# A three-layer graph network on one core: releasing a gather slot by the next group's first product, and own-row rounds on a falling schedule

### What does this kernel compute?

```python
def gcn(x, src, dst, W, b):          # loops added, norm = dinv[src] * dinv[dst]
    xw = x @ W
    return segment_sum(norm[:, None] * xw[src], dst, N) + b

def sage(x, src, dst, Wl, Wr, b):
    mean = segment_sum(x[src], dst, N) / maximum(cnt, 1)[:, None]
    return mean @ Wl.T + x @ Wr.T + b

# N = 6250 nodes, 512 features, 100000 edges sorted by dst
# dst = 6250 * uniform ** 2: low node numbers have many edges, high ones few
x = layernorm(x + gcn(x, ...) + time_emb)
x = layernorm(x + sage(relu(sage(x, ...)), ...))
```

### What does the change do?

The one-column product that ended each window's sum (it signalled `sum_ready`) is left out: the group's second product signals it. A second window that ends in the same group still gets one. The one-column product behind the last window of a group (it signalled `slot_read[n]`) is left out too: slot n-1 is released by the first product of group n, and the waits of GpSimd, VectorE and ScalarE are counted anew. The own-row rounds are no longer one per half block: after half block i, 50 - 49 f^2 of them are to be done, with f = max(1 - (i + 1) / 60, 0), so 3 in the first half block, then 1 or 2, and fewer and fewer until half block 60.

```diff
+    ROUND_HALVES = 60
...
+        def free_again(n, L, uses):
+
+            return L * (NBLK + (n in (0, SLOTS - 1))) + 1 + uses
...
-                        pool.wait_ge(slot_read[n], blk + (fills(n, L) + 1))
+                        pool.wait_ge(slot_read[n], blk + free_again(n, L, 0))
...
-            link(v.tensor_scalar(rooted_w[:, 1:2], iota_s[:, 0:1], 1.0, float(T + 1), ALU.add, ALU.min))
+            link(v.tensor_scalar(rooted_f[:, :], iota_s[:, 0:1], -1.0 / ROUND_HALVES, 1.0 - 1.0 / ROUND_HALVES, ALU.mult,
+                                 ALU.add))
+            link(v.tensor_scalar(rooted_f[:, :], rooted_f[:, :], 0.0, None, ALU.max))
+            link(v.tensor_tensor(rooted_f[:, :], rooted_f[:, :], rooted_f[:, :], ALU.mult))
+            link(v.tensor_scalar(rooted_i[:, :], rooted_f[:, :], -float(T), float(T + 1), ALU.mult, ALU.add))
+            link(v.tensor_copy(rooted_w[:, 1:2], rooted_i[:, :]))
...
-                                   slot_read[(SLOTS - 1, HR - 1)[half]], b + (fills(1, L) + half + 1))
+                                   slot_read[(SLOTS - 1, HR - 1)[half]], b + free_again((SLOTS - 1, HR - 1)[half], L, half))
...
-                    act.wait_ge(slot_read[SLOTS - 1], b + (fills(1, L) + 2))
+                    act.wait_ge(slot_full[SLOTS - 1], b * (16 * CH) + 16 * CH * (fills(SLOTS - 1, L) + 1))
...
-            for n in range(SLOTS):
+            for n in range(SLOTS - 1):
                 pe.sem_inc(slot_read[n], 1)
...
             def window_end(L, n, w1):
                 win = w1 + WT * L
-                mm(sum_ps[:, 0:1], zeros[:, :], zeros[:, 0:1], start=False, stop=True,
-                   skip_group_check=True).then_inc(S["sum_ready"], 1)
...
-                add_rows(oh_next, n, True).then_inc(S["next_used"], 1)
+                add_chunk(oh_next, n, 0, True)
+                add_chunk(oh_next, n, 1, True).then_inc(S["next_used"], 1)
...
                     with pe.If(end > first):
-                        add_rows(oh[:, n, :, :], n, False)
+                        add_chunk(oh[:, n, :, :], n, 0, False).then_inc(slot_read[(n - 1) % SLOTS], 1)
+                        add_chunk(oh[:, n, :, :], n, 1, False).then_inc(S["sum_ready"], 1)
                         with pe.Fori(first & WIN_BITS, end) as w:
+                            with pe.If(w > first):
+                                after_sums().then_inc(S["sum_ready"], 1)
+                            pe.nop()
                             window_end(L, n, ...)
-                        mm(sum_ps[:, 0:1], zeros[:, :], zeros[:, 0:1], start=False, stop=False,
-                           skip_group_check=True).then_inc(slot_read[n], 1)
                     with pe.Else():
-                        add_rows(oh[:, n, :, :], n, False).then_inc(slot_read[n], 1)
+                        add_chunk(oh[:, n, :, :], n, 0, False).then_inc(slot_read[(n - 1) % SLOTS], 1)
+                        add_chunk(oh[:, n, :, :], n, 1, False)
...
                 group(NBLK, 0, ends[0], ends[1])
+                after_sums().then_inc(slot_read[0], 1)
```

More of the change, by code:

```diff
@@ L43, in gnn_resnorm @@
     NL = 3
+    ROUND_HALVES = 60
+    assert ROUND_HALVES < NW
     EC = -(-E // P)
@@ L136, in gnn_resnorm @@
         rooted_w = sb("rooted_w", [P, 2], fp32, mid)
+        rooted_f = sb("rooted_f", [P, 1], fp32, mid)
+        rooted_i = sb("rooted_i", [P, 1], i32, mid)
         half_last = sb("half_last", [P, 1], fp32, mid)
@@ L722, in groups @@
                         half_block(1 - half, bass.ds(b * (SLOTS * CH) + (half + 1) * HR * CH, HR * CH),
-                                   slot_read[(SLOTS - 1, HR - 1)[half]], b + (fills(1, L) + half + 1))
-                half_block(0, slice(0, HR * CH), slot_read[0], fills(0, L) + 1)
+                                   slot_read[(SLOTS - 1, HR - 1)[half]], b + free_again((SLOTS - 1, HR - 1)[half], L, half))
+                half_block(0, slice(0, HR * CH), slot_read[0], free_again(0, L, 0))
                 if L == 0:
@@ L866, in _ @@
                 each(act, ends[0], ends[1], lambda w1: window_end(L, w1))
-                act.wait_ge(slot_read[0], fills(0, L + 1) + 1)
+                act.wait_ge(slot_read[0], free_again(0, L + 1, 0))
                 next_indices(NBLK % 2, 1)
@@ L1008, in weigh, with add_chunk, after_sums @@
                     last.then_inc(S["prod_ready"], 1)
[L1010 to L1015, removed]
+            def add_chunk(of, n, j, fresh):
+                return mm(sum_ps[j * H:(j + 1) * H, :], of[:, j, :], raw[:, n, j, :], start=fresh, stop=False,
+                          skip_group_check=True)
+            def after_sums():
+                return mm(sum_ps[:, 0:1], zeros[:, :], zeros[:, 0:1], start=False, stop=False, skip_group_check=True)
             def by_weights(out_ps, xT, n, done):
```

### What did one profiled run look like?

One profiled execution on the slowest core, in us unless ns is written; L12 is line 12 of the kernel. 1 busy time (PEld: TensorE's weight loads), 2 busy tenths in 40 slices (PEclk: granted clock), 3 DMA queues, 4 the chain that ended last, 5 costly groups with the idle time before them and its releaser, 6 DMA issues.

```text
span 3333.9 us, 49595 instructions
## 1 busy us (share of the span) xinstructions
PE 2787.5 (84%) x10248; PEld 953.9 (29%) x10250; DVE 1071.1 (32%) x2318; ACT 493.6 (15%) x1044; POOL 2245.6 (67%) x2367
## 2 busy tenths in 40 slices
PE   7466777788899878899999889888789898888897
PEld 7211112222222223333333222223233333322222
DVE  8301123344455511122222333321123333333343
ACT  0200011111222200011111111110011111112222
POOL 1277777777777477777766777637777776577662
PEclk9768888999999989999999999998899999999999
DMA  5777777777777577788877777757777776677673
GB/s 192 261 210 209 209 218 220 220 221 226 226 228 225 157 231 231 229 250 247 247 218 228 233 241 238 215 194 229 227 228 236 236 221 201 182 218 228 202 212 114
DMA packets 255898, 729.72 MB, mean 219 GB/s; under 512 B 50026, under 2 KB 51596, under 8 KB 255842
## 3 DMA queue, kind: packets, MB, share of 16 engines
q0 software_dynamic: 187680, 615.14, 62.6%
q1 hardware_dynamic: 52528, 85.56, 7.1%
q10 hardware_dynamic: 15666, 28.72, 2.6%
HBM read 676.34 MB, written 53.71 MB: 219 GB/s over the span
## 4 chain that ended last, share of the span: by engine, by line
PE 58%; issue 14%; POOL 12%; DMA 6%; DVE 4%; DVEq 3%; ACT 2%; POOLq 0%; ACTq 0%; SPq 0%
PE sum_ps L1013 30%; POOL raw L433 12%; PE prod_ps L1005 12%; PE root_ps L1020 11%; DMA raw<-table,idx_ring 3%; PE aggT_ps L995 2%; DMA raw<-rows,idx_ring 2%; ACT half_sum L812 1%; PE root_ps L915 1%; PE selfT_ps L1034 1%; PE sum_ps L969 1%; DVEq L246 1%; DVE oh L707 1%; DVEq L234 1%; DVE X L631 1%
## 5 line engine op out<-in xcount | busy, mean ns | idle before, releaser
L433 POOL DMA_INDIRECT raw<-rows,idx_ring x1564 | 1486.9, 951 | 676.7 <-issue 561.3
L1013 PE MATMUL sum_ps<-raw,oh 128*64 128x512 f32 x4692 | 1243.1, 652 | 347.2 <-DMA raw<-table,idx_ring 154.5
L433 POOL DMA_INDIRECT raw<-table,idx_ring x782 | 748.4, 957 | 281.1 <-issue 264.0
L658 DVE TENSOR_TENSOR agg<-sum_ps,half_sum 64x512 f32<-64x512 f32 x294 | 200.9, 683 | 1291.8 <-ACT half_sum L812 1291.6
L1005 PE MATMUL prod_ps<-W,aggT 128*128 128x512 f32 x1176 | 604.1, 638 | 4.1 <-ACT aggT L802 2.3
L1013 PEld LDWEIGHTS sum_ps<-raw,oh 128*64 128x64 f32 x4692 | 295.7, 143 | 966.0 <-issue 950.9
L1020 PE MATMUL root_ps<-W,selfT 128*128 128x512 f32 x800 | 430.7, 688 | 132.5 <-issue 74.3
L812 ACT ACTIVATE half_sum<-sum_ps 64x512 f32<-64x512 f32 x294 | 174.4, 593 | 1083.8 <-PE sum_ps L969 1080.8
L1013 PE MATMUL sum_ps<-raw,oh_next 128*64 128x512 f32 x1176 | 318.7, 620 | 10.4 <-DVE agg L658 10.4
L707 DVE TENSOR_TENSOR oh<-iota_ps,dst_rel 128x640 f32<-128x640 f32 x237 | 194.5, 821 | 275.3 <-PE sum_ps L1013 220.4
L1020 PEld LDWEIGHTS root_ps<-W,selfT 128*128 128x128 f32 x800 | 166.3, 219 | 389.3 <-issue 386.0
(11 more groups left out here) (137 smaller groups left out, 1004.6 us busy)
## 6 DMA issues: line engine op xcount, KB each, us to landing
selfbuf<-rows ACTq DMA_DIRECT2D x103, 256.0 KB, 3.9
raw<-rows,idx_ring POOLq DMA_INDIRECT x1564, 3.7
rows<-X SPq DMA_DIRECT2D x49, 256.0 KB, 3.9
rows<-hbuf SPq DMA_DIRECT2D x49, 256.0 KB
X<-rows SPq DMA_DIRECT2D x49, 256.0 KB
raw<-table,idx_ring POOLq DMA_INDIRECT x782, 3.7
X<-in_x SPq DMA_DIRECT2D x6, 2048.0 KB
out<-X SPq DMA_DIRECT2D x48, 256.0 KB
```

Of the source, the lines that this page charges most:

```text
L433: nc.gpsimd.indirect_dma_start(out=raw[:, n, j, :], out_offset=None, in_=tables[L][:, :], in_offset=bass.IndirectOffsetOnAxis(ap=idx_ring[ ...
L658: v.tensor_tensor(agg[h * H:(h + 1) * H, :], sum_ps[0:H, :], half_sum[:, :], ALU.add).then_inc(S["agg_ready"], 1)
L1013: last = mm(sum_ps[j * H:(j + 1) * H, :], of[:, j, :], raw[:, n, j, :], start=fresh, stop=False, skip_group_check=True)
```

### How fast was the old version?

| | before |
|---|---|
| median of 3 executions | 3338.43 us (3333.23 to 3339.34) |
| profiled execution | 3335.64 us, span 3333.9 us |
| TensorE products busy | 2787.5 us (84%), 10248 |
| GpSimd busy | 2245.6 us (67%) |
| VectorE busy | 1071.1 us (32%) |
| ScalarE busy | 493.6 us (15%) |
| DMA | 729.72 MB, 219 GB/s over the span |
| chain that ended last | PE 58%, issue 14%, POOL 12%, DMA 6%, DVE 4% |
| one-column products L969, L1072 | 294 of each |

### Did it help?

The edit saved 2.4% of the run time.

| | before | after |
|---|---|---|
| median | 3338.29 us (4 runs, 3333.23 to 3339.34) | 3256.45 us (4 runs, 3249.74 to 3260.23) |
| ratio, 95% interval | | 0.9758 [0.9743, 0.9773] |
| profiled execution, span | 3335.64 us, 3333.9 us | 3249.74 us, 3248.0 us |
| TensorE products | 10248, 2787.5 us busy | 9664, 2715.4 us busy |
| GpSimd busy | 2245.6 us | 2240.1 us |

The account below looks back on a forecast made before the run. Layers two and three were taken as bound by GpSimd's gather first, by TensorE from about the middle. 50 us for the schedule plus 12 us for one-column products made 62 us less: 3276 us, 8 in 10 between 3235 and 3318.

Parts of the forecast that it names:

- 50 us for the schedule: Layers two and three: moving own-row rounds to earlier half blocks was counted as 50 us saved.
- 12 us for the one-column products: Layers two and three: removed products free 0.11 us each, two per window; 26 us at most, 12 counted.
- The gather sets the pace, 1.25 us per gather on GpSimd: Layers two and three are bound by the gather first, at 1.25 us each; layer one should hardly move.
- TensorE binds from the middle of layers two and three: From about the middle TensorE binds; stretches 1700:1900 and 2800:3000 lose 20 and 35 us against 1.25 us per gather.
- Ten rounds per layer moved, at 2.96 us each: About ten own-row rounds leave where TensorE binds: 30 us per layer, 60 us in layers two and three.
- The cap that I set beside it: GpSimd's idle time that is not issue in layers two and three, 115 us, caps the schedule's gain.
- The later release of a slot costs nothing: Releasing a slot later costs one product out of ten slots, counted as nothing.
- The way to slower: Early rounds in a row stall TensorE on loads and VectorE's addition: 96 us added, half hidden, about 3365 us; slower 0.06.

### Why was the prediction right, and which terms were mis-sized?

The forecast was 3276 us, 62 us less, in a range of 3235 to 3318; the kernel took 3256.45 us, 82 us less. The mechanism came out as forecast; both terms of the sum, 50 us for the schedule and 12 us for the one-column products, were too small: alone, the two parts gave 61 and 21 us.

The main cause: own-row rounds left half blocks in which TensorE had more to do than the gather of a half block takes, and went to ones in which it had less. With the schedule alone the kernel took 3279.8 us, 61 us less than before. Measured by the starts of the gathers, half blocks 24 to 56 of layers two and three were 77 us over GpSimd's pace before and under 4 us after the whole change. In 200 us of layer three (2800 to 3000) GpSimd started 132 gathers before and 157 after, of some 160 that its pace allows.

**The gather sets the pace, 1.25 us per gather on GpSimd.** Forecast from the early stretch of the profile; right. Gathering half of each row left the time unchanged (3259.7 us) and GpSimd at 952 ns per gather, while the DMA rate fell from 240 to 136 GB/s. The Trainium skill, in Perfetto Trace Analysis, section DMA Instruction — SWDGE (GPSIMD), says that the length shown for such an instruction is the time in which the descriptors are generated, not that in which data move. The runs agree: with the same number of rows, half of the bytes left the length as it was (951 and 952 ns).

**TensorE binds from the middle of layers two and three.** Right for half blocks 24 to 56 and again from 64 on. Worked out from rows, as an estimate: a half block costs TensorE about 4.6 us of sums (twenty products; twelve show 2.79 us) and about 1.5 us of its share of the gap at the block's start; each tile that ends in it adds 6.2 us (by start-to-start times of the timeline 3.8 us for the product with the weights, 1.9 us for the next window's sums, 0.5 us for the transposes), and there are about 0.016 h tiles at half block h, since the target nodes follow a square; each round adds 4.06 us. The gather of a half block takes 12.5 us. Near half block 50 the old schedule makes this 6.1 + 5.0 + 4.1 = 15.2 us, the new one 6.1 + 5.0 + 1.1 = 12.2 us. (Measured before, half blocks 40 to 48 took 14.2 us each in layer two and 15.7 us in layer three, where the estimate for 44 is 14.6.) At the very start the new one makes 6.1 + 1.6 x 4.06 = 12.6 us. So the falling curve over 60 half blocks lies close to 12.5 us as long as it has rounds to place, which is why it beats its neighbours on both sides: over 45 half blocks the kernel took 3293.9 us, over 77 it took 3305.8 us, and spread evenly over 60 it took 3360.8 us, more than before the change. Behind half block 60 no round is left to move, and the estimate rises to 13.0 us at 70 and 13.8 us at 78: there the changed kernel still loses 16 us in layer two and 24 us in layer three, most of what it has above GpSimd's pace.

**Ten rounds per layer moved, at 2.96 us each: the mis-sized term.** A whole round costs 4.06 us in most cases. The 2.96 came from a timeline that had been cut at 2900 us, in the middle of a round: its row showed four of eight products. Uncut, the same round of the kernel before reads:

```profile
2896.91 5.39 PE L1020 MATMUL root_ps<-W,selfT 128*128 128x512 f32 x8 [2.79 <-DVE X L631]
2902.14 0.60 PE L1034 MATMUL selfT_ps<-ident,selfbuf 128*128 128x128 f32 x4
```

It took 5.76 us to the next sums at 2902.67: about one round in four of the kernel before is as slow as this or nearly so (over 4.5 us for its eight products), and about one in seven after the change. The page could have told it: 800 products of that line are 100 rounds of eight. With 4.06 us the ten rounds of two layers are 81 us, not 60. I counted 50 of the 60; 61 of the 81 came. A round that leaves a half block saves only as much as that half block was over the pace, and half blocks 24 to 56 were over it by 77 us in all, of which 66 went with the schedule alone. The cap that I set beside it, 115 us of GpSimd's idle time that is not "issue", was no cap: that part fell by 22 us only and the "issue" part by 60, as the wait for a slot stood there.

**12 us for the one-column products.** Mis-sized too: without them, under the old schedule, the kernel took 21 us less (ratio 0.9937). I took 0.11 us for each, from one row, and 118 of the 294 windows. By the timelines, as medians where TensorE did not wait, the product behind eight sums frees 0.04 us (1.91 to 1.87 us until the product with the weights). The other one frees 0.21 us where no transposes stand ahead of it (1.12 to 0.91 us from the next window's sums to the next group's) and nothing where they do (1.60 us both times). In the kernel before these steps are 2892.45 to 2893.04 (0.59 us for the transposes and the product) and 2906.47 to 2907.59 (1.12 us):

```profile
2892.45 0.66 PE L995 MATMUL aggT_ps<-ident,agg 128*128 128x128 f32 x4
2892.94 0.17 PE L1072 MATMUL sum_ps<-zeros 128*128 128x1 bf16 x1
2893.04 1.08 PE L1013 MATMUL sum_ps<-raw,oh 128*64 128x512 f32 x4
...
2906.47 1.08 PE L1013 MATMUL sum_ps<-raw,oh_next 128*64 128x512 f32 x4
```

In the changed kernel, without the product, 2812.47 to 2813.06 (0.59 us again) and 2820.01 to 2820.92 (0.91 us):

```profile
2812.47 0.66 PE L1007 MATMUL aggT_ps<-ident,agg 128*128 128x128 f32 x4
2813.06 1.08 PE L1024 MATMUL sum_ps<-raw,oh 128*64 128x512 f32 x4
...
2820.01 1.08 PE L1024 MATMUL sum_ps<-raw,oh_next 128*64 128x512 f32 x4
2820.92 2.75 PE L1024 MATMUL sum_ps<-raw,oh 128*64 128x512 f32 x12
```

That makes about 0.15 us per window and not 0.22, so the price was too high and the number of windows too low: 21 us are worth about half of all 294. I counted only stretches of layers two and three where the gather waits. But at the end of every layer TensorE still has a full ring of slots and the densest window ends ahead of it, with no gather left: about half of this part's gain is there (with them gone under the old schedule, the gap between the gathers of layers two and three went from 43 to 39 us, the one at the end from 45 to 41). The products put back, one per window and then both, cost 12 and 26 us. Four of them in a row per window cost 29 us in all, 25 ns each over the run. The wait list of the changed kernel (us in total, times, longest) has a line that the kernel before had not:

```profile
PE prod_ps L1017 <- issue: 25.7, 69, 0.4
```

With the one-column product ahead of it put back, 15.2 us of this wait remain, so about 10 us of it stand where the product was. The rest came with the new code for a window's end; what in it causes the wait was not tried.

**The later release of a slot costs nothing.** Right within what can be measured: with both one-column products back and only the late release kept, the kernel took 56 us less than before; with the early release and the same schedule, 61 us less; their intervals overlap.

**The way to slower: rounds in a row that wait for their loads and for VectorE, 3 us each.** It is there, and too small. The start of layer two after the change:

```profile
1159.27 5.40 PE L1034 MATMUL root_ps<-W,selfT 128*128 128x512 f32 x8 [3.01 <-ACT selfT L820]
1166.35 0.66 PE L1048 MATMUL selfT_ps<-ident,selfbuf 128*128 128x128 f32 x4 [1.68 <-DMA selfbuf<-rows]
1167.69 3.70 PE L1034 MATMUL root_ps<-W,selfT 128*128 128x512 f32 x8 [0.69 <-ACT selfT L836]
1171.23 0.65 PE L1048 MATMUL selfT_ps<-ident,selfbuf 128*128 128x128 f32 x4
1172.56 3.70 PE L1034 MATMUL root_ps<-W,selfT 128*128 128x512 f32 x8 [0.69 <-ACT selfT L836]
```

A second round in a row waits 0.69 us for ScalarE's copy, at most some 2 us with the load, not 3; and it stands where the ring of ten slots takes it up. It would have had to be much more: GpSimd kept 161 gathers per 200 us from 1165 on. TensorE's waits for VectorE's own-row additions did not grow either: 55 us in the kernel before, 50 us after.

**What is left.** With three quarters of the rounds' products left out the kernel still took 3232.1 us, so placing the rounds better could give about 22 us, as an estimate. As much came from the start of the blocks: reading both kinds of counts with one load instead of two gave 3231.8 us, ratio 0.9689 [0.9676, 0.9703] to the kernel before, and brought layer two's gathers to 978 us, where 976 is the least. Layer three stays at 999 us. Its own-row additions take VectorE two instructions instead of one, and TensorE waits 40.9 us for them, but nearly all of that (39.9 us) lies before 2800 us, where the layer loses only some 6 us against GpSimd's pace; 16 of its 23 us are lost in the last 14 half blocks, which have no rounds. Why those cost layer three 16 us and layer two 1 us is not shown.

### What carries over to other kernels?

Where one engine gives a fixed pace and another has work that comes unevenly, write the second one's time for each step of the loop beside the pace, and lay the movable work so that the sum is flat; a curve that merely moves it, or spreads it evenly, can lose (3360.8 us against 3256.45 us here). Judge it by the count of the pacing engine's instructions per stretch, not by anyone's busy share. And read the length of a unit of work from a whole unit: a timeline cut at the edge of its window showed half of one.

### What did the runs show of the hardware that was not expected?

**Loading counts into TensorE's registers stalls its products.** The timeline of the changed kernel at a block's start:

```profile
1950.99 1.08 PE L1024 MATMUL sum_ps<-raw,oh_next 128*64 128x512 f32 x4
1956.36 3.68 PE L1024 MATMUL sum_ps<-raw,oh 128*64 128x512 f32 x8 [4.29 <-issue]
```

Loads with medians of 1.90 us (eleven counts) and 0.78 us (three) stand in such gaps. One load of fourteen took 1.98 us, and 78 loads fewer made the kernel 22 us faster and the gaps 23 us shorter in sum (198.5 to 175.8). The two medians do not fill the 4.29 us shown, and what the rest of it is stays open. The Trainium skill, in DMA: Bandwidth & Descriptors, section Latency and other measured facts, gives a floor of about 600 ns for a `tensor_load`. The trace's shortest, 549 ns for two values, is a little below it, and more values took longer: 784 ns for three, 1.90 us for eleven, 1.98 us for fourteen.

**Less work on TensorE lowered its clock.** With 600 products left out the granted clock in the first 200 us of layer two was 0.81 of full speed, against 0.96 after the change and 0.86 before it (mixes of the two levels, 1.2 and 2.4 GHz), and busy time fell by 163 us over the whole run where 265 were expected. The move of rounds to the start of the layers ran the other way: it filled idle time there, and the clock of that stretch rose from 0.86 to 0.96.
